# Expert layer on eight cores: another order for the end of the attention, the logits and the down projections

## The edit

The change moves work on every engine but SP, and alters three pieces.

PE. The centring of x (four matmul passes for each half) comes right after the product of queries and keys, followed by four fillers, then the product that makes `mout`, then the bias. The value product, which stood first, now comes after them and after z. Both units' high parts of up 0 come before the sums of squares. The logits are made transposed, [64 experts x 512 tokens], by three matmuls of 512 columns, copied by ACT into SBUF, and turned by four transposes which stand behind the high part of the third unit. `AHEAD` is 9 and `UP_AFTER` is gone: after nine ups, down j and up 9+j take turns until up 16. The last pair's fp32 products, and the low part of down 15, go into the two banks of the last column parts, and `o_ps` is complete before them.

ACT rounds the three up chunks in a row before the exponentials, writes the exponentials and their sums into SBUF instead of PSUM, no longer copies `mout`, and has relu and square in turn from the ninth relu on.

DVE does the up chunk's subtraction, then the deviation, z and the softmax, and only then the copies of the values, of `mout` and of the bias, and the router weights' low part. At the end the sum is made in two column parts, each just before its last addition. POOL's first `up_lo` subtractions wait for the softmax.

```diff
-AHEAD = 14
-UP_AFTER = {1: 14, 2: 15, 3: 16}
+AHEAD = 9
-WARM = [8, 2, 0]
+WARM = [8, 2, 4]
...
+            pool.wait_ge(s_pn, 2)
             for p in UP_LO_POOL:
                 up_low(pool, p)
...
+            act.wait_ge(s_lgTp, 1)
+            act.copy(lgT, lgT_ps).then_inc(s_lgT, 1)
+            relu(0)
             act.wait_ge(s_logit, 1)
             act.activation(score[:], logit[:], ACT.Sigmoid).then_inc(s_score, 1)
-            relu(0)
...
             for k in range(NPAIR):
-                if k in UP_AFTER:
-                    relu(UP_AFTER[k])
+                if AHEAD + k < NPAIR:
+                    relu(AHEAD + k)
                 while done < min(NPAIR, k + SQ_LEAD + 1):
...
             dve.wait_ge(s_down, NPAIR - 1)
-            dve.scalar_tensor_tensor(out=y, in0=o_ps, scalar=ob[:], in1=xT[:], op0=ALU.add,
-                                     op1=ALU.add).then_inc(s_sum, 1)
-            dve.wait_ge(s_sum, 1)
             for k, cols in enumerate(LAST):
-
+                dve.scalar_tensor_tensor(out=y[:, cols], in0=o_ps[:, cols], scalar=ob[:], in1=xT[:, cols], op0=ALU.add,
+                                         op1=ALU.add).then_inc(s_sum, 1)
+                dve.wait_ge(s_sum, k + 1)
                 dve.wait_ge(s_last, k + 1)
                 dve.tensor_tensor(y[:, cols], y[:, cols], last_ps[k], ALU.add).then_inc(s_y, 1)
...
+            pe.wait_ge(s_mt, 1)
             pe.wait_ge(s_wv, 1)
+            for i in range(2):
+                pe.matmul(x2h_ps[i], cmat[:, 0:H], xT[:, HALF[i]], start=True, stop=False)
+            keep_warm(o_ps, WARM[2])
+            pe.matmul(mout_ps[0:D], moutT[:], cmat[:], start=True, stop=True)
+            pe.wait_ge(s_ob, 1)
+            pe.matmul(bias_ps, cmat[:, 0:H], ob[:], start=True, stop=True).then_inc(s_mp, 2)
+
             pe.wait_ge(s_ctxv, 1)
+            pe.wait_ge(s_z, NT)
             for i in range(2):
                 for b in range(2):
                     ins = pe.matmul(v_ps[:, i, b, :], ctxT_v[:, i, b, :], wv[:], start=True, stop=True)
...
+            def logits_transposed():
+
+                pe.wait_ge(s_rwlo, 1)
+                pe.matmul(lgT_ps, rw_hi[:], x_hi[:], start=True, stop=False)
+                pe.matmul(lgT_ps, rw_lo[:], x_hi[:], start=False, stop=False)
+                pe.wait_ge(s_xlo, 2)
+                pe.matmul(lgT_ps, rw_hi[:], x_lo[:], start=False, stop=True).then_inc(s_lgTp, 1)
...
-            for j in range(1, AHEAD):
+            for j in range(2, AHEAD):
                 up_product(j)
...
-            for j in range(NPAIR):
-                if j in UP_AFTER:
-                    up_product(UP_AFTER[j])
+            for j in range(NPAIR - 1):
+                if AHEAD + j < NPAIR:
+                    up_product(AHEAD + j)
                 down_product(j)
```

More of the change, by code:

```diff
@@ L466, in _ @@
             act.activation(moutT[:], moutT_ps, ACT.Copy, scale=tg[:, 0:1]).then_inc(s_mt, 1)
-            up_high(0)
-            act.wait_ge(s_mp, 1)
-            act.copy(mout[0:D], mout_ps[0:D]).then_inc(s_m, 1)
+            for c in range(UP_BY_ACT):
+                up_high(c)
             act.copy(rw_hi[:], par("rwT")).then_inc(s_rwhi, 1)
-            up_high(1)
             for t in range(NT):
                 act.wait_ge(s_z, t + 1)
-                if t == 2:
-                    act.wait_ge(s_bias, 1)
-                act.activation(p_e[t // 2][:, t % 2, :], z_s[:, t, :], ACT.Exp,
-                               accum_out=den[t // 2][:, t % 2:t % 2 + 1]).then_inc(s_p, 1)
-            up_high(2)
+                act.activation(p_e[:, t, :], z_s[:, t, :], ACT.Exp, accum_out=den[:, t:t + 1]).then_inc(s_p, 1)
             act.wait_ge(s_pTp, 1)
@@ L583, in _ @@
             dve.tensor_scalar(var_s[:], qgq[:], 1.0 / (SEQ - 1), 0.0, ALU.mult, ALU.max).then_inc(s_var, 1)
-            dve.wait_ge(s_vp, 1)
-            for t in range(2):
-                rows = slice(t * SEQ, (t + 1) * SEQ)
-                dve.tensor_copy(v_s[rows, t], v_ps[rows]).then_inc(s_v, 1)
-            dve.wait_ge(s_biasp, 1)
-            dve.tensor_copy(bias_c[:], bias_ps).then_inc(s_bias, 1)
             up_low(dve, 0)
-            dve.wait_ge(s_rwhi, 1)
-            dve.tensor_tensor(rw_lo[:], par("rwT"), rw_hi[:].bitcast(F32), ALU.subtract).then_inc(s_rwlo, 1)
             dve.wait_ge(s_sigma, 1)
@@ L606, in _ @@
                 dve.wait_ge(s_p, 2 * (i + 1))
-                dve.reciprocal(rden[:, two], den[i]).then_inc(s_rden, 1)
+                dve.reciprocal(rden[:, two], den[:, two]).then_inc(s_rden, 1)
                 dve.wait_ge(s_rden, i + 1)
-                dve.tensor_tensor(p_n[:, two, :], p_e[i], rden[:, two].unsqueeze(2).to_broadcast([P, 2, SEQ]),
+                dve.tensor_tensor(p_n[:, two, :], p_e[:, two, :], rden[:, two].unsqueeze(2).to_broadcast([P, 2, SEQ]),
                                   ALU.mult).then_inc(s_pn, 1)
+            dve.wait_ge(s_vp, 1)
+            for t in range(2):
+                rows = slice(t * SEQ, (t + 1) * SEQ)
+                dve.tensor_copy(v_s[rows, t], v_ps[rows]).then_inc(s_v, 1)
             dve.wait_ge(s_pTp, 2)
             dve.tensor_copy(pT[:, 1, :], pT_ps[1]).then_inc(s_pT1, 1)
+            dve.wait_ge(s_mp, 2)
+            dve.tensor_copy(mout[0:D], mout_ps[0:D]).then_inc(s_m, 1)
+            dve.tensor_copy(bias_c[:], bias_ps).then_inc(s_bias, 1)
+            dve.wait_ge(s_rwhi, 1)
+            dve.tensor_tensor(rw_lo[:], par("rwT"), rw_hi[:].bitcast(F32), ALU.subtract).then_inc(s_rwlo, 1)
             dve.wait_ge(s_ap, 2)
@@ L824, in _ @@
             ins.then_inc(s_vp, 1)
-            pe.wait_ge(s_mt, 1)
-            pe.matmul(mout_ps[0:D], moutT[:], cmat[:], start=True, stop=True).then_inc(s_mp, 1)
-            pe.wait_ge(s_ob, 1)
-            pe.matmul(bias_ps, cmat[:, 0:H], ob[:], start=True, stop=True).then_inc(s_biasp, 1)
-            pe.wait_ge(s_v, 2)
-            for i in range(2):
-                if i == 0:
-                    pe.wait_ge(s_m, 1)
-                else:
-                    pe.wait_ge(s_z, NT)
-                pe.matmul(x2h_ps[i], cmat[:, 0:H], xT[:, HALF[i]], start=True, stop=False)
             for i in range(2):
@@ L883, in up_product, with full_last @@
                     up_low_x(i)
+            def full_last():
+                for part, cols in enumerate(LAST):
+                    for k, i in enumerate(range(NU - PAIR, NU)):
+                        pe.matmul(last_ps[part], dn_raw[:, i, :], act_t[NPAIR - 1][:, k, cols], start=(k == 0), stop=False)
             def down_product(j):
                 units = range(j * PAIR, (j + 1) * PAIR)
-                if j == NPAIR - 1:
-                    pe.wait_ge(l_dnfull, 16 * len(DN_FULL))
-                    pe.wait_ge(s_g, PAIR * (j + 1))
-                    for part, cols in enumerate(LAST):
-                        for k, i in enumerate(units):
-                            ins = pe.matmul(last_ps[part], dn_raw[:, i, :], act_t[j][:, k, cols], start=(k == 0),
-                                            stop=(k == PAIR - 1))
-                        ins.then_inc(s_last, 1)
-                    return
                 if j in FULL:
@@ L952, in _ @@
             up_high_x(0)
+            up_high_x(1)
             sums_of_squares()
[L954 to L956 removed]
+            logits_transposed()
             for i in range(PAIR):
                 up_low_x(i)
[L959 removed]
+            up_high_x(PAIR)
+            logits()
+            up_low_x(PAIR)
+            up_high_x(PAIR + 1)
+            up_low_x(PAIR + 1)
+            attention_out()
+            for j in range(2, AHEAD):
                 up_product(j)
[L961 to L962 removed]
                 if j == SHARED_WEIGHTS:
```

54 lines of the change are left out of this document (31 added, 23 removed).

## The program it belongs to

```python
q, k, v = layernorm(x) @ Wq + bq, ctx @ Wk + bk, ctx @ Wv + bv        # head of 8
s = q @ k.T / sqrt(128);  s = (s - mean(s)) / (std(s, ddof=1) + 1e-8)
head = softmax(s + mask * -1e-32) @ v
x = x + tanh(g0) * (tile(head, 16) @ Wout + bout)

xf = layernorm(x)
scores = sigmoid(xf @ router_w.T)                                      # 64 experts in 8 groups
# best 4 groups by the sum of their two best (scores + bias), best 8 experts in them, weights * 2.5
routed = sum_e weight_e * (relu(xf @ up_w[e]) ** 2 @ down_w[e])        # 64 experts, 64 wide
shared = relu(xf @ shared_up) ** 2 @ shared_down                       # 256 wide
out = x + tanh(g1) * (routed + shared)
```

## The kernel as it stood

| what | us |
|---|---|
| three runs | 93.0, 93.01, 95.04 |
| median | 93.01 |
| profiled execution, its own time | 92.26 |
| span of its slowest core (4) | 90.1 |
| spans of the eight cores | 86.9 to 90.1 |
| busy on core 4: PE, DVE, ACT, POOL | 80.7, 55.9, 44.0, 28.8 |

### Profiler output for the unedited kernel

One profiled execution on the slowest core, in us unless ns is written; L12 is line 12 of the kernel. 1 busy time (PEld: TensorE's weight loads), 2 busy tenths in 40 slices (PEclk: granted clock), 3 DMA queues, 4 the chain that ended last, 5 costly groups with the idle time before them and its releaser, 6 DMA issues.

```text
span 90.0 us, 1076 instructions; the slowest of 8 cores (86.9 to 90.1 us)
## 1 busy us (share of the span) xinstructions
PE 80.7 (90%) x329; PEld 55.8 (62%) x329; DVE 55.9 (62%) x140; ACT 44.0 (49%) x65; POOL 28.8 (32%) x47
## 2 busy tenths in 40 slices
PE   6999996896999999999999999999999777777980
PEld 2268863572998627878878856656786444444850
DVE  5624418525435999331953307689699999999570
ACT  2324505628505360599999889585999300000000
POOL 6046141992120000007970580972022222220000
PEclk9999555569555555999999999999999999999999
DMA  1989999999999200000000050629646666661003
GB/s 37 296 176 224 270 323 291 294 328 320 339 364 308 103 0 0 0 0 0 0 0 4 16 217 7 227 86 379 240 177 229 237 233 229 231 233 66 0 0 117
DMA packets 5189, 14.86 MB, mean 165 GB/s; under 512 B 832, under 2 KB 1344, under 8 KB 5184
## 3 DMA queue, kind: packets, MB, share of 16 engines
q0 software_dynamic: 2592, 9.31, 29.6%
q1 hardware_dynamic: 2304, 5.28, 20.5%
q10 hardware_dynamic: 288, 0.22, 0.8%
HBM read 8.24 MB, written 0.26 MB: 94 GB/s over the span
## 4 chain that ended last, share of the span: by engine, by line
PE 68%; DVE 18%; issue 7%; ACT 4%; DVEq 0%; ACTq 0%
PE banks L876 10%; PE banks L870 10%; PE banks L871 10%; DVE g_lo L653 9%; PE banks L902 6%; PE banks L762 5%; DVE own L646 4%; PE banks L857 2%; PE banks L823 2%; PE banks L847 2%; PE banks L893 2%; PE banks L914 2%; PE banks L922 2%; PE banks L837 1%; DVE up_raw L646 1%
## 5 line engine op out<-in xcount | busy, mean ns | idle before, releaser
L646 DVE TENSOR_TENSOR own<-own,banks 128x1024 f32<-128x1024 f32 x11 | 13.3, 1217 | 9.0 <-ACT own L508 9.0
L504 ACT ACTIVATE own<-banks 128x1024 f32<-128x1024 f32 x13 | 13.0, 1027 | 8.1 <-PE banks L876 8.0
L870 PE MATMUL banks<-x_hi,up_hi 128*128 128x512 f32 x34 | 16.4, 483 | 0.6 <-ACT x_hi L488 0.6
L876 PE MATMUL banks<-x_lo,up_hi 128*128 128x512 f32 x34 | 14.8, 440 | 0.0
L871 PE MATMUL banks<-x_hi,up_lo 128*128 128x512 f32 x34 | 14.6, 429 | 0.0
L508 ACT ACTIVATE own<-own 128x1024 f32<-128x1024 f32 x13 | 13.4, 1054 | 0.0
L340 POOL TENSOR_TENSOR up_lo<-up_raw,up_hi 128x512 fp32r<-128x512 f32 (+1 forms) x5 | 6.8, 1404 | 15.7 <-DVE own L644 15.7
L914 PE MATMUL banks<-g_lo,dn_hi 128*128 128x512 f32 x24 | 8.2, 424 | 3.7 <-DVE g_lo L653 3.6
L653 DVE TENSOR_TENSOR g_lo<-own,g_hi 128x1024 fp32r<-128x1024 f32 x8 | 9.9, 1250 | 0.0
L870 PEld LDWEIGHTS banks<-x_hi,up_hi 128*128 128x128 f32 x34 | 7.1, 210 | 4.5 <-issue 1.5
L910 PE MATMUL banks<-g_hi,dn_hi 128*128 128x512 f32 x24 | 9.8, 409 | 0.0
(11 more groups left out here) (166 smaller groups left out, 114.4 us busy)
## 6 DMA issues: line engine op xcount, KB each, us to landing
g_hi<-own POOLq DMA_DIRECT2D x8, 512.0 KB, 3.0
dn_raw<-in_dn SPq DMA_DIRECT2D x4, 512.0 KB, 16.9
g_hi<-up_raw POOLq DMA_DIRECT2D x4, 512.0 KB, 2.9
dn_hi<-in_dn POOLq DMA_DIRECT2D x3, 512.0 KB, 13.9
up_raw<-in_up SPq DMA_DIRECT2D x3, 256.0 KB, 4.6
up_raw<-in_up SPq DMA_DIRECT2D x2, 384.0 KB, 7.1
up_hi<-in_up POOLq DMA_DIRECT2D x2, 384.0 KB, 12.4
up_raw<-in_up SPq DMA_DIRECT2D x1, 640.0 KB, 9.8
```

Source lines behind the costliest of these rows:

```text
L504: act.activation(act_t[j], h_ps[SLOT_OF[j]], ACT.Relu).then_inc(s_relu, 1)
L646: dve.tensor_tensor(act_t[j], act_t[j], weight.unsqueeze(1).to_broadcast([P, PAIR, NTOK]), ALU.mult).then_inc(s_g, PAIR)
L870: pe.matmul(h, up_hi[:, i, :], x_hi[:], start=True, stop=False)
L876: ins = pe.matmul(h, up_hi[:, i, :], x_lo[:], start=False, stop=True)
```

## A guess before measuring

It took PE at 1.2 GHz to bound the stretch before up 3 and DVE the tail; +1.0 - 3.6 - 2.9 = -5.5 us took the median from 93.01 to 87.5 us, range 85.3 to 90.3.

## On the chip

Run time went down by 5.3%.

| | before | after |
|---|---|---|
| median (five runs of each) | 93.01 us | 87.98 us |
| profiled execution | 92.26 us | 87.98 us |
| span of its slowest core | 90.1 us | 85.9 us |

The ratio is 0.947, with a 95% interval of 0.942 to 0.952. The forecast was 87.5 us with a range of 85.3 to 90.3. The sum came out, but by luck: the first two of its three terms failed, on the slowest core the third did too, and the errors cancelled. Some executions, with the cores of one die at a lower clock, take some per cent longer; the medians here are over all executions and the ratios over the others alone.

The account below looks back on a forecast made before the run.

Parts of the forecast that it names:

- Part 3: Up 3 to the end: alternating ups and downs relieves the tail that DVE sets, 50.6 us against 53.5, -2.9 us.
- Part 1: Attention up to the first up: more PE work ahead of the transposes, at 1.2 GHz throughout, +1.0 us.
- since core 4's clock was low on this stretch: Attention after the query-key product: reason given for taking +1.0 us, beside the fillers' 1.7 us as only new dense work.
- The rival of the early clock: Attention: fillers and centring raise the clock until the value weighting, this term becomes -2.0, total 84.5 us; chance 0.13.
- the rest stands: Within the early-clock rival: only the attention's term changes, to -2.0, the later terms stay as forecast, giving 84.5 us.
- Part 2: First up to up 3: an earlier, longer dense run raises the clock sooner, 11.4 us against 15.0, -3.6 us.
- I take it that every core catches the rise in it: First up to up 3: the clock rises on every core 6.4 to 9.5 us after the first up, 8.4 taken.
- the late one: Rival, first up to up 3: clock rises as late as before, this stretch gives 0.9, total 90.2 us; chance 0.16.
- The router's cover of 0.5 us: Routed weights' transposes ahead of up 7: router ends at 16.5, PE arrives at 17.0 us after the first up.
- the rival: Router chain 4 us later: PE waits 3.5 us at the routed transposes, the clock falls, 97.4 us; chance 0.05.
- a factor of 1.48/1.215: DVE instructions beside POOL's six pieces grow by it if those slid behind up 16, +1.6 us; not in the sum.
- the pieces end before the supply chain starts: POOL's dn_lo pieces finish before DVE sets the pace behind up 16, so the sum holds no contention cost.

Follow-up runs that it names:

- e2: Changed kernel with the old turn of ups and downs (14 ups ahead, then 14 to 16 between downs 0 to 3); median 91.7 us, ratio 0.996 to the kernel before.
- e4: Changed kernel with the end as before (down 15's low part, then the last pair's products, one sum instruction); median 88.1 us, ratio 0.943 to the kernel before.
- e1: Changed kernel without the four fillers behind the centring; median 88.2 us, ratio 0.955 to the kernel before.
- e3: Changed kernel with twelve small logits matmuls instead of three wide ones, no ACT copy or transposes; median 92.1 us over eight runs from 89.2 to 95.8.
- e5: Changed kernel with the attention's part of the output moved from behind up 1 to behind up 7; median 88.3 us, ratio 0.956 to the kernel before.
- e7: Changed kernel with POOL's third and fourth dn_lo pieces ahead of the DMA of g_hi 4; median 88.4 us, ratio 0.946 to the kernel before.
- e8: Changed kernel with late attention's part, squares one pair earlier, early dn_lo pieces and the old end together; median 84.5 us, ratio 0.908 to the kernel before.
- e10: The version of e8 with the routed weights' transposes behind up 7 instead of up 6; 85.2 us, ratio 0.903 to the kernel before.
- e6: Changed kernel with ACT's squares one pair earlier (SQ_LEAD 7 instead of 6); median 87.2 us, ratio 0.931 to the kernel before.

## Review

### Why the prediction was right in sum and wrong in two terms

**Part 3, -2.9 us: right but for the slowest core.** 50.85 us on six cores (52.8 on core 4) against 50.6 forecast, and 2.7 less than before. PE's waits are where the working put them, at downs 11, 12 and 13: 0.25, 0.59 and 0.60 us. The tail is 3.2 against 3.4. e2 shows that the alternation alone gives 3.0, and e4 that the new end takes 0.7 back, which the prediction had priced at 0.9 without seeing that the old end would have been free. Core 4's slow store, 1.1 us, was in nobody's account and sits on the slowest core, beside the 0.8 that it carried over from its late rise.

**Part 1, +1.0 us: wrong in sign.** The step that failed is "since core 4's clock was low on this stretch", from which I took 1.2 GHz throughout. The clock rose at 14.5 to 16 on seven of eight cores, so that the products behind the fillers took half. The price list itself was nearly right: from the end of the query-key product to the first up the working has 11.9 us, and core 0, on which no rise came, took 12.1; without the fillers it would have 10.2, and e1 took 10.7. The rival of the early clock described what happened here, with the clock up to the value weighting, and I gave it 0.13. Its -2.0 was met by core 4 with -2.1 (0.24 of it because the query-key product ended earlier); on six others the stretch took 10.05 to 10.15 us against 10.9 to 11.7 before, so 0.8 to 1.6 less. What failed of that rival is "the rest stands": parts 2 and 3 did not on the slowest core, and its 84.5 did not come.

**Part 2, -3.6 us: mis-sized.** On seven cores the stage took 11.3 to 12.0 us, and 11.4 was forecast; the rise came 7.4 to 9.0 us after the first up, and 8.4 was forecast. But the step "I take it that every core catches the rise in it" failed on core 4, which rose 15.3 us after its first up and gave back 1.35 in this stage and lost 0.8 in the next. The sum is over the slowest core, and the slowest core is the one that misses it: a chance per core has to be taken to the eighth. And the mean core had not been at 15.0 before, but at 13.0. Why core 4 missed the rise stays open: e3 shows that the small logits make a late rise more frequent, and e5 cannot show that the shallow product does. On core 4 two rivals came true at once, the early clock for part 1 and nearly the late one for part 2 (a rise at 34.8, of which the list of signs of being wrong had 36); the chances treat each alone.

**The sum.** -5.5 forecast, -4.2 on the slowest core of the profiled executions and -5.0 in the medians. The median came nearer than the span partly because it lay 0.75 us above the profiled execution before and not at all above it after. +1.0 was -2.1, -3.6 was -1.35, -2.9 was -0.8, the last one because of what core 4 carried over and of its store.

**The rest.** The router's cover of 0.5 us was no wait here, and became one of up to 0.56 in e5, as soon as PE came earlier: the rival had the right place and far too large a size. The rule on POOL and DVE from the Trainium skill (GPSIMD Engine Reference, Specifications: the two share their SBUF interfaces, and DVE's instructions with two SBUF inputs contend) was weighed with a factor of 1.48/1.215, which is misread: the low of 1.48 us met a piece for 0.39 us only. The trace agrees with the rule, but what it shows is no factor: a low gets longer by nearly the time that pieces run beside it, 3.98 us instead of 1.21 for low 4. Had the six pieces of 1.27 us each slid behind up 16 in a row, as the estimate supposed, they would by this cost DVE some 6 us and not 1.6: their 7.6 less one multiplication of 1.2, an estimate from these rows. They did not slide: the last ended at 54.2 and up 16 at 64.9 on core 4, so that "the pieces end before the supply chain starts" held. What the working left out is low 4, ahead of that chain. That it cost nothing in the sum is what e7 shows.

### What to carry to other kernels

Price each stage by itself and on every core. A total that comes out can hide two wrong terms, and the slowest of eight cores is the one for which the unlikely case happened, not the typical one.

When one engine feeds another from behind a phase of other work, interleave the two phases so that the feeder never idles. Here that was worth 3.0 us, and then its own supplier (ACT's squares) and its neighbour (POOL's subtractions) set the rest: in the stage, each alone brought 0.5 us and nothing, and with both (and two more edits, e8) PE's waits in the downs went on six of eight cores.

Work put in only to raise a clock has to be charged in full, and on every core. Four fillers gained 0.6 us on the usual core on which they raised it and lost 1.4 where they did not, and on 11 of 72 cores they did not; in the time of the slowest core nothing is left of them.

Count a stage from an event that the edit cannot touch. Two executions whose first ups stood at 20.95 and 20.87 looked alike, but one had started that stretch 0.47 us later. And when an instruction is moved out of a stage, look at the stages on both sides of it together: e5 shortened one on all eight cores and lengthened the next by about as much.

### What the runs showed of the hardware that I had not expected

- A DVE subtraction of 128x1024 with both operands in SBUF took 3.98 us when two POOL subtractions ran 2.5 us beside it, 2.82 with 1.7 us of them, 1.48 with 0.39 and 1.21 without, so it all but stood still while POOL ran; POOL's two took 2.52 us beside it and 2.55 beside DVE instructions with an operand in PSUM. DVE multiplications of the same size with one operand in PSUM beside such pieces kept their 1.2 us (50.19, beside POOL's pieces of 48.60 to 51.15).
- The clock rose on seven of eight cores after four fillers and 2 us of centring ahead of them, and fell again at 18.3 to 21.1; on core 1 PE had no idle stretch above 0.56 us between the fillers and the first up.
- The clock row can miss a fall. Core 4 of e1 and core 2 of e10 have mean clocks of 0.997 and 1.00, yet their value weightings took the slow 1.87 us and not 1.05. The times of the products decide.
- The last stores of a core, 160 and 96 KB, took 1.05 to 2 us longer on single cores (3.9 to 4.7 us from PE's last matmul to the end instead of 3.2 or 2.5), in the profiles of the changed kernel and of e2, e4, e6 and e10; the eight cores of the kernel before show none. The cause was not tried.
